# Cross-attention and expert routing on one core: four weights loaded between the inputs of steps 0 and 1, the enqueues of step 2 moved between gathers, and the rank sum shortened

## The diff under test

The loads of weights 0 to 3 are issued before the inputs of step 1 and those of weights 4 to 7 after them. The inputs of step 2 (halves 4 and 5) follow from SP's queue, ahead of the first fetch of records, and halves 6 and 7 behind it; the later ones stay with ACT, without the former earliest slot (HOLD). Weight work moves to other slots, part of it to slots 8 to 14. Context scoring moves to slots 2 and 3 of a step, two columns a slot. All tile stages move one slot forward. POOL issues the gathers of tiles 0 to 3 at slot 22, the enqueues of step 2 at slots 26 and 27, and the gathers of tiles 4 to 7 at slot 28; before, all eight gathers came at slot 23, ahead of those enqueues. The rank of a step takes two matmuls instead of nine, with three additions on DVE ahead of them.

```diff
-SCORE, ROUTED, RANKED, ENQUEUED, ROWS_AT = 6, 8, 9, 10, 14
+CTX, SCORE, ROUTED, RANKED, ENQUEUED, ROWS_AT = 2, 6, 8, 9, 10, 13
...
-SUMS_AT = (16, 16, 16, 16, 17, 17, 18, 18)
-HIGH_AT = (17, 17, 18, 18, 19, 19, 20, 21)
-PLUS_AT = (17, 17, 17, 17, 18, 18, 19, 19)
-LOW_AT = (18, 18, 19, 19, 19, 19, 20, 21)
-BOUNDS_AT, WIDEST_AT, SCALES_AT = (16, 16), (17, 19), (17, 19)
-HOLD = 17
-GATHER, SQUARE, MIX, NORM, MULTIPLY, FINISH, SCATTER = 23, 26, 31, 32, 34, 35, 36
+SUMS_AT = (8, 8, 8, 8, 16, 16, 16, 16)
+HIGH_AT = (12, 12, 17, 17, 18, 18, 20, 20)
+PLUS_AT = (9, 9, 9, 9, 17, 17, 18, 18)
+LOW_AT = (14, 17, 18, 18, 19, 19, 20, 21)
+BOUNDS_AT, WIDEST_AT, SCALES_AT = (9, 16), (9, 18), (9, 18)
+ACT_LOADS = 8
+GATHER, SQUARE, MIX, NORM, MULTIPLY, FINISH, SCATTER = 22, 25, 30, 31, 33, 34, 35
...
-            return [m for m in range(IN_BUFS + 1, 2 * NS)
-                    if u == max(used(half_before(m) // 2, half_before(m) % 2) + 1, HOLD + m // 2 - 2)]
+            return [m for m in range(ACT_LOADS, 2 * NS) if u == used(half_before(m) // 2, half_before(m) % 2) + 1]
...
+            for e in range(W_BATCH_E):
+                sp.dma_start(w_stage[e], w_T[e]).then_inc(w_in[e], 16)
             load_ctx(2)
             load_ctx(3)
             load_x(2)
             load_x(3)
-            for e in range(E):
+            for e in range(W_BATCH_E, E):
                 sp.dma_start(w_stage[e], w_T[e]).then_inc(w_in[e], 16)
             sp.dma_start(no_rows[:, :], blank).then_inc(blank_in, 16)
...
+            load_ctx(4)
+            load_ctx(5)
+            load_x(4)
+            load_x(5)
...
                 fetch_meta(g)
+                if g == 0:
+                    for m in range(6, ACT_LOADS):
+                        load_ctx(m)
+                    for m in range(6, ACT_LOADS):
+                        load_x(m)
...
-                if u == GATHER:
-                    for n in range(TS):
+                if u == GATHER or u == GATHER + 6:
+                    for n in range(4) if u == GATHER else range(4, TS):
                         gather(n)
...
-                pe.wait_ge(route, at(ROUTE, s, "onehot"))
+                pe.wait_ge(route, at(ROUTE, s, "sums8"))
...
-                for k in range(TS + 1):
-                    last = nc.tensor.matmul(ps_rank.rearrange("p t e -> p (t e)"),
-                                            (ones_b if k else before_b)[:, :],
-                                            onehot_pad[:, TS - k:2 * TS + 1 - k, :].rearrange("p t e -> p (t e)"),
-                                            start=(k == 0), stop=(k == TS))
+                ranks = ps_rank.rearrange("p t e -> p (t e)")
+                nc.tensor.matmul(ranks, before_b[:, :], onehot_pad[:, TS:, :].rearrange("p t e -> p (t e)"),
+                                 start=True, stop=False)
+                last = nc.tensor.matmul(ranks, ones_b[:, :], sums8[:, :, :].rearrange("p t e -> p (t e)"),
+                                        start=False, stop=True)
...
-                    s = step_at(u, c)
+                    s = step_at(u, CTX + c // 2)
...
+                routed(s, "onehot")
+                tt(sums2[:, TS:2 * TS, :], onehot, onehot_pad[:, TS - 1:2 * TS - 1, :], ALU.add).then_inc(route, 1)
+                routed(s, "sums2")
+                tt(sums4[:, TS:2 * TS, :], sums2[:, TS:2 * TS, :], sums2[:, TS - 2:2 * TS - 2, :], ALU.add)\
+                    .then_inc(route, 1)
+                routed(s, "sums4")
+                tt(sums8[:, 1:TS + 1, :], sums4[:, TS:2 * TS, :], sums4[:, TS - 4:2 * TS - 4, :], ALU.add)\
+                    .then_inc(route, 1)
```

More of the change, by code:

```diff
@@ L98 @@
 SPLIT = ["hi", "rest", "mid", "lo", "cleared"]
-ROUTE = ["best", "is_best", "payload", "key", "best_key", "onehot", "rank", "mean_diff", "rank_own", "counts",
+ROUTE = ["best", "is_best", "payload", "key", "best_key", "onehot",
+         "sums2", "sums4", "sums8", "rank", "mean_diff", "rank_own", "counts",
          "mean_sum", "entry_f", "mean_product", "entry", "var"]
@@ L172, in build @@
         onehot = onehot_pad[:, TS:2 * TS, :]
+        sums2 = sb("sums2", [P, 2 * TS + 1, E], BF16)
+        sums4 = sb("sums4", [P, 2 * TS + 1, E], BF16)
+        sums8 = sb("sums8", [P, TS + 1, E], BF16)
         counts = sb("counts", [P, E], FP32)
@@ L373, in _, with alone @@
             sp.dma_start(bias[:, :], mlp_bias.partition_broadcast(P)).then_inc(bias_in, 16)
+            def alone(semaphore, value):
+                sp.wait_ge(semaphore, value)
+                sp.sem_inc(sp_waited, 1)
             def load_ctx(m):
                 k, turn = input_buffer(m)
+                if m > IN_BUFS:
+                    alone(c_scored, 2 * half_before(m) + 2)
                 sp.dma_start(c_first if k == IN_BUFS else c_in[:, k, :, :], ctxT[m // 2, m % 2])\
@@ L381, in load_x @@
                 k, turn = input_buffer(m)
+                if m > IN_BUFS:
+                    alone(x_scored, 2 * half_before(m) + 2)
                 sp.dma_start(x_first if k == IN_BUFS else x_in[:, k, :, :], xT[m // 2, m % 2])\
@@ L393, in _ @@
             load_x(3)
-            for e in range(E):
+            for e in range(W_BATCH_E, E):
                 sp.dma_start(w_stage[e], w_T[e]).then_inc(w_in[e], 16)
             sp.dma_start(no_rows[:, :], blank).then_inc(blank_in, 16)
-            def alone(semaphore, value):
-                sp.wait_ge(semaphore, value)
-                sp.sem_inc(sp_waited, 1)
+            load_ctx(4)
+            load_ctx(5)
+            load_x(4)
+            load_x(5)
             def end_queues():
@@ L579, in slot @@
                     split_high(e)
-                for m in loads_at(u, lambda s, h: s * TS + 2 * h + 1):
+                for m in loads_at(u, lambda s, h: s * TS + CTX + h):
                     load_ctx(m)
@@ L796, in _ @@
             nc.vector.memset(onehot_pad[:, :, :], 0.0)
+            for sums in (sums2, sums4, sums8):
+                nc.vector.memset(sums[:, :, :], 0.0)
             nc.vector.memset(enc_tab[:, :], 0.0)
@@ L1112, in small @@
                             work(g)
-                    if u == TS + ENQUEUED + TS * g + (4 if g > 0 else 9):
+                    if u == TS + ENQUEUED + TS * g + (4 if g > 0 else 8):
                         pick_scales(g)
```

## The computation

```python
B, S, H, E = 32, 512, 512, 8          # x, ctx: [32, 512, 512] float32
# 1: attention scores, with w = mlp_weight[0]
enc = ctx @ w[:512]                   # one number per context row
dec = layernorm(x) @ w[512:]          # one number per token
x = x + dec[:, :, None] + enc[:, None, :] + mlp_bias[0]
# 2: one expert of eight per token
z = layernorm(x)
chosen = argmax(z @ gate_w.T, axis=-1)
x = x + z + expert_w[chosen] @ z      # expert_w[e] is 512 x 512, per token
```

## The kernel as it stood

| | before |
|---|---|
| median of 3 runs | 638.12 us |
| the profiled execution's own time | 636.4 us |
| its span in the profile | 634.1 us |
| PE / DVE / POOL / ACT busy | 557.1 / 470.7 / 417.3 / 344.1 us |
| DMA rate from 20 to 80 us, in stretches of 20 us | 372, 389, 398 GB/s |
| PE busy from 40 to 60, 80 to 100, 100 to 120 us | 3.44, 11.50, 16.12 us |
| PE busy from 160 to 300 us | 138.12 us |
| share of the chain that ended last, PE / DMA / POOL | 75 / 11 / 6% |

### One profiled run, no edit

One profiled execution on the slowest core, in us unless ns is written; L12 is line 12 of the kernel. 1 busy time (PEld: TensorE's weight loads), 2 busy tenths in 40 slices (PEclk: granted clock), 3 DMA queues, 4 the chain that ended last, 5 costly groups with the idle time before them and its releaser, 6 DMA issues.

```text
span 634.1 us, 14434 instructions
## 1 busy us (share of the span) xinstructions
PE 557.1 (88%) x3815; PEld 291.7 (46%) x3870; DVE 470.7 (74%) x1422; ACT 344.1 (54%) x671; POOL 417.3 (66%) x404
## 2 busy tenths in 40 slices
PE   4702565999999999999999999999999989999993
PEld 2301232545555555555545554555555545555551
DVE  2367983787878888888878786878787959786761
ACT  1068562555555656565555555555555656666740
POOL 2362555767777777777767777777777777757331
PEclk9955586999999999999999999999999989999998
DMA  8999984887989898989897989786827364443110
GB/s 306 422 339 393 406 315 134 214 282 227 303 208 324 201 321 203 316 213 318 202 306 203 320 203 320 203 290 171 266 66 196 78 198 164 144 117 121 68 74 7
DMA packets 59114, 145.29 MB, mean 229 GB/s; under 512 B 32796, under 2 KB 33180, under 8 KB 49824
## 3 DMA queue, kind: packets, MB, share of 16 engines
q0 software_dynamic: 25776, 67.54, 35.0%
q10 hardware_dynamic: 8064, 58.72, 27.8%
q1 hardware_dynamic: 25200, 18.11, 9.2%
HBM read 112.42 MB, written 35.83 MB: 234 GB/s over the span
## 4 chain that ended last, share of the span: by engine, by line
PE 75%; DMA 11%; POOL 6%; issue 4%; DVE 1%; ACT 1%; SPq 1%; POOLq 0%; ACTq 0%; DVEq 0%
PE ps_mm L739 51%; PE ps_lnT L718 9%; POOL queue L441 5%; PE ps_e L615 5%; DMA meta<-queue 4%; PE ps_x L647 4%; DMA xb<-in_x,meta 4%; PE ps_bcast L710 2%; DMA queue<-payload,entry 2%; PE ps_rows L701 1%; DMA c_in<-in_ctxT 1%; PE ps_route L687 1%; PE ps_x L655 1%; ACT ln L553 1%; DVE res L1090 1%
## 5 line engine op out<-in xcount | busy, mean ns | idle before, releaser
L739 PE MATMUL ps_mm<-w_all,hiT 128*128 x1080 | 324.4, 382 | 0.5
L739 PE MATMUL ps_mm<-w_all,loT 128*128 x540 | 205.8, 381 | 0.0
L454 POOL DMA_INDIRECT xb<-in_x,meta x136 | 147.4, 1084 | 76.4 <-issue 31.5
L561 ACT ACTIVATE hiT<-ps_lnT 128x512 f16<-128x512 f32 x135 | 80.6, 597 | 187.1 <-PE ps_lnT L718 187.1
L460 POOL DMA_INDIRECT out<-res,meta x135 | 136.6, 1012 | 64.2 <-issue 35.4
L441 POOL DMA_INDIRECT queue<-payload,entry x128 | 129.6, 1012 | 67.8 <-issue 35.1
L1090 DVE SCALAR_TENSOR_TENSOR res<-ps_mm,pick_scale,xb 128x512 f32<-128x512 f32 x135 | 101.4, 751 | 92.6 <-PE ps_mm L739 91.0
L739 PEld LDWEIGHTS ps_mm<-w_all,hiT 128*128 128x128 f16 x1080 | 100.0, 98 | 127.2 <-issue 27.1
L531 ACT ACTIVATE junk<-xb,meta 128x512 bf16<-128x512 f32 x136 | 97.0, 713 | 34.2 <-DMA xb<-in_x,meta 30.7
L1076 DVE SCALAR_TENSOR_TENSOR xb<-xb,delta,ps_bcast 128x512 f32<-128x512 f32 x136 | 100.6, 740 | 13.6 <-PE ps_bcast L710 10.7
L553 ACT ACTIVATE ln<-xb,ln_bias,rstd 128x512 f32<-128x512 f32 x135 | 108.3, 802 | 0.0
(11 more groups left out here) (118 smaller groups left out, 423.2 us busy)
## 6 DMA issues: line engine op xcount, KB each, us to landing
c_in<-in_ctxT ACTq DMA_DIRECT2D x28, 1024.0 KB
x_in<-in_xT ACTq DMA_DIRECT2D x28, 1024.0 KB, 8.1
w_all<-in_w_T SPq DMA_DIRECT2D x8, 1024.0 KB, 30.2
c_in<-in_ctxT SPq DMA_DIRECT2D x3, 1024.0 KB
x_in<-in_xT SPq DMA_DIRECT2D x3, 1024.0 KB, 10.9
meta<-queue SPq DMA_DIRECT2D x136, 3.0 KB, 3.3
xb<-in_x,meta POOLq DMA_INDIRECT x136, 6.9
out<-res,meta POOLq DMA_INDIRECT x135
```

Source lines behind the costliest of these rows:

```text
L454: pool.indirect_dma_start(xb[:, n % X_BUFS, :], None, x_rows, bass.IndirectOffsetOnAxis(ap=meta[:, n, 0:1].bitcast(U32), axis=0), bounds_c ...
L561: nc.scalar.activation(hiT[:, n % 2, :], ps_lnT[:, :], ACT.Copy).then_inc(hi_set, 1)
L739: last = nc.tensor.matmul(ps_mm[:, n % 2, :], lhs[:, n % 2, xs], w[:, bass.ds(e, 1), here].rearrange("p a h -> p (a h)"), start=(k == 0), ...
```

## Timing with the edit

New time over old: 1.0205, so slower.

The changed kernel takes 652.29 us (median of 4 runs, 646.32 to 654.69) against 638.05 us (the kernel before, now with a fourth run): a ratio of 1.0205, with a 95% interval of 1.0153 to 1.0257. It is slower. The profiled execution is the quickest of its four, 646.32 us, with a span of 644.5 us.

What follows compares the result with a forecast made beforehand. PE was taken to bound the kernel from about 106 us on, so the time was tile 1's multiply start plus PE's work behind it. 638 - 6.5 (start) - 3 (matmuls) = 628 us, range 617 to 638 us.

Steps and rivals of the forecast that it cites:

- one for the start: Start of the kernel: tile 8's gather goes at 90 us, 9 us earlier, of which 6 to 7 us count.
- one for PE's matmuls: PE's work behind the start: seven of nine rank matmuls go, 5 us over 14 steps, only 3 us counted for POOL's DMAs.
- the term behind these enqueues: At the start: step 2's enqueues at 73 to 83 us, then tile 8's gather at 90 us.
- A rival: At the start: step 1's enqueues 11 us later, tile 8's gather about 105 us, 644 us; slower by over 1%: 0.08.

## Looking back

### Why the prediction was wrong

The change made the kernel slower by 2% (638.05 to 652.29 us, ratio 1.0205, and 1.0134 when it was timed again on another chip), where 628 us was forecast, faster. The main cause is the shift of all tile stages one slot forward against the routing. With these stages alone put back, and everything else of the change kept, the kernel took 626.29 us against 630.29 us on that chip, a ratio of 0.9929. The shift turns a change that gains 0.7% into one that loses 1.3 to 2%. That the shift does it is shown; by which of two ways, DVE's crowded slots or the shorter way of the records and rows, is shown only in part.

**The step that failed: the shift was given no term.** The sum had one for the start and one for PE's matmuls, and it took the tile stages' new slots for neutral, since every engine still does the same work. The three additions that DVE took over from seven rank matmuls had no term either, though with the nine matmuls back in the changed kernel the ratio fell from 1.0134 to 1.0039. An engine that runs a list of slots in order takes, in each slot, what that slot holds. In each slot it finishes one tile ("res" below). DVE works on routing in slots 0 and 1 of a step of eight. With the old stages the norm's variances fell into slot 1 and its deltas into slot 2. With the new ones they fall into slots 0 and 1. DVE's timeline of the changed kernel shows slot 0, from one tile's last operation to the next one's:

```profile
232.59 0.75 DVE L1118 SCALAR_TENSOR_TENSOR res<-ps_mm,pick_scale,xb 128x512 f32<-128x512 f32 x1 [2.51 <-PE ps_mm L757]
...
234.51 0.22 DVE L946 TENSOR_REDUCE best<-ps_x 128x8 f32<-128x64 f32 x1
...
235.80 0.19 DVE L964 TENSOR_TENSOR sums<-onehot_pad 128x64 bf16<-128x64 bf16 x1
236.02 0.19 DVE L966 TENSOR_TENSOR sums<-sums 128x64 bf16<-128x64 bf16 x1
236.25 0.19 DVE L969 TENSOR_TENSOR sums<-sums 128x64 bf16<-128x64 bf16 x1
236.36 0.18 DVE L919 CAST enc_lhs<-enc_now 128x8 bf16<-128x8 f32 x1
236.57 0.17 DVE L921 TENSOR_TENSOR enc_rest<-enc_now,enc_lhs 128x8 f32<-128x8 f32 x1
236.66 0.16 DVE L1073 TENSOR_TENSOR ss<-ss,meta 128x4 f32<-128x4 f32 x1
236.85 0.17 DVE L1075 TENSOR_SCALAR ss<-ss 128x4 f32<-128x4 f32 x1
236.93 0.75 DVE L1118 SCALAR_TENSOR_TENSOR res<-ps_mm,pick_scale,xb 128x512 f32<-128x512 f32 x1
...
240.41 0.20 DVE L1080 RECIPROCAL rstd<-std 128x8 f32<-128x8 f32 x1
...
241.16 0.75 DVE L1118 SCALAR_TENSOR_TENSOR res<-ps_mm,pick_scale,xb 128x512 f32<-128x512 f32 x1
```

The two ss operations are the variances, and the reciprocal begins the deltas. The rows of "res" at 236.93 and 241.16 us show no idle time before them: DVE goes from one slot into the next without a gap, 4.34 and 4.23 us a slot. Here is the same place with the stages back, where slot 1 ends at 231.86 us with the variances in it, and the deltas stand in slot 2:

```profile
228.30 0.75 DVE L1118 SCALAR_TENSOR_TENSOR res<-ps_mm,pick_scale,xb 128x512 f32<-128x512 f32 x1
...
231.55 0.18 DVE L1073 TENSOR_TENSOR ss<-ss,meta 128x4 f32<-128x4 f32 x1
231.77 0.17 DVE L1075 TENSOR_SCALAR ss<-ss 128x4 f32<-128x4 f32 x1
231.86 0.75 DVE L1118 SCALAR_TENSOR_TENSOR res<-ps_mm,pick_scale,xb 128x512 f32<-128x512 f32 x1
...
234.52 0.19 DVE L1080 RECIPROCAL rstd<-std 128x8 f32<-128x8 f32 x1
```

By medians over nine steps slots 0 and 1 last 4.36 and 4.03 us in the changed kernel and 4.07 and 3.57 us with the stages back, 0.75 us in each step. In the old kernel the same two slots took 4.36 and 4.21 us but had 0.89 and 0.57 us of idle DVE time, because PE scored a context column in each of slots 0 to 3. The change packs that scoring into slots 2 and 3. So the slots in which PE became light are those that DVE made heavy. This fits that the shift by itself cost the old kernel only 0.5% (634.22 against 630.29 us).

The Trainium skill, VectorE: DVE Perf Modes, in the section "The TRN2 errata — SBUF-src ops pay a fixed extra latency per instruction", says that "many small tiles pay it per-tile". This case's trace agrees: 4 values a partition took 0.16 us and 64 values 0.19 us in the lines above, so it is the count of these small operations that fills the slot, and not their size.

**What the crowding costs was tried twice.** With DVE's three additions taken out and the nine matmuls put back the ratio was 1.0039 against 1.0134 on the same chip, so less work in slot 0 pays. But the slot fell by 0.68 us and the step did not fall (32.65 against 32.46 us); the gain lay at the start and behind the last routing. With five small DVE operations moved from slots 0 and 1 to slots 6 and 7 the two slots fell to 4.03 and 3.62 us; the ratio was 1.0098, against 1.0134 for the changed kernel, with overlapping intervals. The strongest sign for the crowding comes from the kernel with the weights loaded in their old order and the stages still shifted: there POOL had no wait for records ahead of a gather between 130 and 510 us, and the step was still 32.27 us, against 31.76 us with the stages back on the same chip.

**The rest of the shift's cost goes with the way from the routing to the tiles.** That way, over POOL's enqueues, the fetch of the records and the gathers, became one slot shorter. The chain that ended last in the profile of the changed kernel runs along it. Here is a part of it (start, us, what); between the last two lines it holds little but POOL's own DMAs and the idle time between them:

```profile
285.15 6.42 DMA queue<-payload,entry
...
291.87 3.45 DMA meta<-queue
...
319.66 6.52 DMA xb<-in_x,meta
```

POOL has 24 DMAs in each step, of some 1 us and 0.3 us to the next, so some 31 us of the 33, and little room to make up a wait. Between 130 and 510 us it waited for records ahead of a gather for 13.2 us in this profile, in the second profile of the same kernel, whose step was 0.46 us shorter, for 8.9 us, and with the stages back for 0.3 us:

```profile
POOL xb L472 <- DMA meta<-queue: 13.2, 7, 4.6
POOL xb L472 <- DMA meta<-queue: 8.9, 4, 4.7
POOL xb L472 <- DMA meta<-queue: 0.3, 1, 0.3
```

PE's share of the last chain tells the same: 75% in the old kernel, 24 and 41% in the two profiles of the changed one, 76% with the stages back. After tile 95, where the last step is routed, 8 tiles take 32.6 us in the changed kernel, 31.1 us with the five small operations moved, and 28.2 us with the stages back. It is not the gathers alone: with the stages back and only the gathers left one slot early the kernel took 632.84 us against 635.42 us (0.9959), with 6.7 us of waits for records. How the cost divides between DVE's slots and this shorter way is not settled. Where one was relieved, part of the time came back in slot 7 or in slots 2 and 3.

**The start: forecast 6.5 us earlier, measured 3.6 us later.** The forecast had tile 8's gather at 90 us; it went at 100.24 us. Step 1's enqueues ended at 60.9 us (forecast near 55), the records were asked for at 62.6 us (forecast 60), the first four gathers ended at 74.4 us (forecast 68) and step 2's enqueues ran from 77.9 to 87.9 us (forecast 73 to 83). So 5 of the 10 us of the miss had come up by then. The other 5 us are the term behind these enqueues, the one that was sized worst: 7 us were allowed for the records of tile 8, and 12.4 us passed. From the start of the last enqueue it took 8.4 us before SP asked for the records, with the DMA engines 0.93 busy, where the old kernel needed 4.5 us with them 0.37 busy. Four MB of inputs had been issued by SP from 68.4 us and four more by ACT between 67.0 and 84.1 us. The Trainium skill, DMA: Bandwidth & Descriptors, in "Latency and other measured facts", puts the HBM's access latency at 0.2 us on average and 2 us at high load. The direction agrees with the 4.5 and 8.4 us, which cover a whole enqueue and are larger. The gathers of tiles 4 to 7, now behind the enqueues, met the same traffic, and tile 4's square waited 10.41 us.

With the weights and their work back behind step 1's inputs the last enqueue needed 5.1 us, tile 8's gather went at 96.37 us and tile 1 was finished at 110.61 us, as in the old kernel; the ratio fell to 1.0066. But moving the five small DVE operations brought tile 1 to 110.96 us too, with the weights left in their new order, so which of the two holds up the start is open. A rival had been named with the forecast: step 1's enqueues held up, step 2's still behind the weight splits, tile 8's gather at about 105 us and the time at 644 us. It had the sign of the start right, but not the path: step 2's enqueues ended 5 us earlier than before, not later. It priced the start at 6 us, of which 3.6 came, and the measured time lies beyond it.

**The matmuls: 3 us were counted, and no run shows them alone.** The 3 us stood for seven of nine rank matmuls, capped because POOL was thought to have no room. In the changed kernel the exchange of these matmuls for DVE's additions was a loss, of 0.95% by the run with the nine back. With the stages back POOL kept up with a step of 31.76 us, and the whole kernel was 4.0 us faster than the old one on that chip (626.29 against 630.29 us), though tile 1 was finished 2.4 us later than in the old profile. That makes some 6 us gained behind the start (an estimate from these two differences), which the matmuls share with the context scoring packed into slots 2 and 3. The profiles, 32.43 and 31.76 us a step, would say 9 us, but they come from two chips.

### What to carry to other kernels

In a kernel whose engines all run one list of slots, moving a group of stages changes which works share a slot, though no work is added. Before such a shift, add up each engine's work by slot, place by place of the period: the slot costs what its slowest engine needs. Look for the idle time in front of an engine's first operation in a slot: where it is 0.00, that engine has taken over there, even if its mean busy share, 74% here, looks safe. Then follow the way from one stage to the next through the queues as well: a slot taken from it is missing when an engine like POOL, with 24 DMAs in a step of 32 us, has no room to make up a wait. Relieving one crowded slot by 0.68 us did not shorten the step.

A wait that the profile shows (13.2 us of POOL for records between 130 and 510 us) is a suspect and not a verdict. Bringing half of such waits (6.7 us) back in the kernel with the stages put back cost 0.3%. And a step read from one profile is no match for a step of another chip: the same old kernel took 628.40 to 638.05 us on four chips, so compare ratios, or profiles of one chip.

### What the runs showed that was not expected

- Moving nothing but the gathers one slot nearer to their use, from three slots to two, took the kernel from 644.27 to 727.42 us, 13%. The rows then came up to 7.1 us late, and with four engines waiting in a ring one step took 41.0 us (tile 23 to tile 31).
- The granted clock of PE stayed at 0.50, 1.2 GHz, in each stretch from 60 to 100 us in the changed kernel, with PE 8.1 and 9.0 us busy in 20. Before it was 0.62 and 0.90 there, with PE 11.6 and 11.5 us busy. At 1.2 GHz the four transposes of a tile took 1.1 us instead of 0.6 us.
- The loss of one unaltered kernel against its predecessor was 2.05% on one chip and 1.34% on another, with intervals that just overlap. Slots 0 and 1, in which DVE does not idle, repeated to 0.07 us; slot 7, in which it waits, differed by 0.4 us.
